# A two-stage kernel (windowed attention, then routed experts): fixed first tile per expert, 39 slots, expert steps written out, last two turns reordered

**Profiler page.** One profiled execution on the slowest core, in us unless ns is written; L12 is line 12 of the kernel. 1 busy time (PEld: TensorE's weight loads), 2 busy tenths in 40 slices (PEclk: granted clock), 3 DMA queues, 4 the chain that ended last, 5 costly groups with the idle time before them and its releaser, 6 DMA issues.

```text
span 304.3 us, 10486 instructions
## 1 busy us (share of the span) xinstructions
PE 250.2 (82%) x3407; PEld 211.0 (69%) x3408; DVE 206.4 (68%) x782; ACT 165.8 (54%) x412; POOL 133.2 (44%) x209
## 2 busy tenths in 40 slices
PE   7778999799999999999999999741069797898950
PEld 5556777688888777977888777621059686797940
DVE  7683789479889889689898698647225456364530
ACT  2452677178577586486675655310068676686720
POOL 8691023064355246246344443554003465466571
PEclk9675899599999999799999999955559999999995
DMA  6598989525635554454555600101233344244100
GB/s 214 175 246 219 336 242 248 136 74 123 154 110 129 119 149 100 104 147 104 120 146 153 144 21 20 37 35 71 51 91 100 106 109 130 71 121 132 48 34 0
DMA packets 65007, 37.04 MB, mean 122 GB/s; under 512 B 37294, under 2 KB 60082, under 8 KB 64704
## 3 DMA queue, kind: packets, MB, share of 16 engines
q1 hardware_dynamic: 62144, 30.07, 38.4%
q0 software_dynamic: 2816, 6.37, 5.8%
HBM read 20.60 MB, written 16.33 MB: 121 GB/s over the span
## 4 chain that ended last, share of the span: by engine, by line
PE 61%; DVE 13%; issue 8%; SPq 7%; DMA 3%; POOL 3%; ACT 1%; POOLq 0%; DVEq 0%; ACTq 0%
PE bank L848 10%; PE bank L647 8%; PE bank L610 5%; PE bank L829 4%; PE bank L630 3%; PE bank L634 3%; PE bank L834 3%; PE bank L584 3%; DMA k_t<-qk_terms 3%; PE bank L597 3%; PE bank L589 2%; SPq L384 2%; PE bank L678 2%; PE bank L664 2%; PE bank L671 2%
## 5 line engine op out<-in xcount | busy, mean ns | idle before, releaser
L561 POOL DMA_INDIRECT out<-o_rows,o_idx x40 | 39.3, 983 | 47.3 <-DVE o_idx L1376 39.6
L931 ACT ACTIVATE e_t<-bank,lne 128x512 f32<-128x512 f32 x64 | 42.1, 683 | 25.6 <-PE bank L634 25.5
L1091 DVE TENSOR_REDUCE negmax<-bank 128x8 bf16<-128x512 f32 x64 | 42.0, 685 | 7.2 <-PE bank L610 6.6
L533 POOL DMA_INDIRECT rows_by_expert<-rows,dest x32 | 32.4, 1012 | 19.8 <-POOL rows L521 13.8
L848 PE MATMUL bank<-t,g 128*128 128x128 f32 (+1 forms) x320 | 39.9, 279 | 0.0
L647 PE MATMUL bank<-v_t,e_t 128*64 128x18 f32 x1024 | 35.6, 212 | 2.3 <-ACT e_t L931 1.8
L848 PEld LDWEIGHTS bank<-t,g 128*128 128x128 f32 x320 | 37.3, 192 | 0.0
L647 PEld LDWEIGHTS bank<-v_t,e_t 128*64 128x64 f32 x1024 | 32.6, 138 | 4.7 <-ACT e_t L931 2.6
L630 PE MATMUL bank<-negmaxT,sel 128*128 128x128 bf16 x256 | 35.7, 225 | 0.0
L634 PE MATMUL bank<-q_t,k_t 128*128 128x64 f16 x512 | 35.7, 196 | 0.0
L634 PEld LDWEIGHTS bank<-q_t,k_t 128*128 128x128 f16 x512 | 32.5, 100 | 2.1 <-issue 0.3
(11 more groups left out here) (163 smaller groups left out, 582.9 us busy)
## 6 DMA issues: line engine op xcount, KB each, us to landing
qk_terms<-qk_hl SPq DMA_DIRECT2D x64, 128.0 KB, 2.3
in_rows<-rows_by_expert SPq DMA_DIRECT2D x40, 130.0 KB
q_t<-qk_terms SPq DMA_DIRECT2D x16, 256.0 KB
k_t<-qk_terms SPq DMA_DIRECT2D x64, 64.0 KB
w_in<-in_ffn SPq DMA_DIRECT2D x3, 768.0 KB, 6.1
rows_by_expert<-zeros SPq DMA_DIRECT2D x8, 130.0 KB, 2.8
x_all<-in_x SPq DMA_DIRECT2D x1, 1024.0 KB, 8.4
c_t<-in_ctx SPq DMA_DIRECT2D x1, 1024.0 KB, 9.5
```

What stands on the lines that cost most here:

```text
L533: nc.gpsimd.indirect_dma_start(by_expert, bass.IndirectOffsetOnAxis(ap=dest[:, r, i:i + 1], axis=0), rows[:, r, i, :], None).then_inc(scat ...
L561: nc.gpsimd.indirect_dma_start(out, bass.IndirectOffsetOnAxis(ap=o_idx[:, r, i:i + 1], axis=0), o_rows[:, r, i, :], None, bounds_check=TOK ...
L931: fn(e_t[:, i, hh].rearrange("p a b c -> p (a b c)"), ST[hh][:, :], ACT.Exp, bias=lne_col, scale=SCALE).then_inc(e_done[hh], 1)
L1091: v.tensor_reduce(negmax[:, i, 8 * hh:8 * hh + 8], A[hh][:, :].rearrange("p (a b) -> p a b", b=S), X, ALU.max, negate=True).then_inc(max_d ...
```

**Starting point.**

- median of 3 runs: 306.35 us
- profiled execution: 306.09 us, its span 304.3 us
- TensorE busy: 250.2 us (82%), mean granted clock 0.886
- VectorE, ScalarE, GpSimd busy: 206.4, 165.8, 133.2 us
- first matmul of the expert stage: at 220.0 us

**Reference program.**

```python
x = x + xattn(layernorm(x), ctx, ctx, Wq, bq, ..., Wo, bo)   # 16 heads of 8, window mask covers all 64 keys, softmax
n = layernorm(x)
h = layernorm(n) * ln_gamma + ln_beta
shared = silu(h @ sw1.T) @ sw2.T                 # sw1, sw2: weights quantised to -1, 0, 1 times a row scale
e, p = argmax, max of softmax(h @ router_w.T)    # one of 8 experts for each token
x = x + shared + p * (silu(h @ ew1[e].T) @ ew2[e].T)
```

**Modification.** The table covers only the second and later tiles of the experts: 31 slots (`LATER_SLOTS`). The first eight slots, two in each of the first four steps (`FIXED` = 4), are the first 128 rows of experts 0 to 7, at constant addresses and with constant experts. Their `valid` column comes from the counts. With 8 + 31 = 39 slots there are still 20 steps, and the last has one tile; all operations of that step are half as wide. SyncE, TensorE and ScalarE wait for the table only at step 4, VectorE before its first step as before. SyncE waits for the scatters first. All steps are written out. TensorE's step 0 has its first layer ahead of turn(1). ScalarE does one Silu on a column before its first step. In turn 16 the attention's transposes stand ahead of the routing of chunk 14 and the projection ahead of its counting, and ScalarE and VectorE follow; the transposes and the projection of chunk 15 use the score banks. In turn 17 the counts are three matmuls into another bank, behind `count`, and GpSimd's `add_seen` is left out. Two-part updates of one semaphore in `finish_rows` become one.

The diff, cut to its core. In order: sizes, banks, steps, SyncE, GpSimd, TensorE, ScalarE, VectorE.

```diff
-    SLOTS = -(-((TOKENS + EXPERTS * (TILE - 1)) // TILE) // 8) * 8
-    STEPS = SLOTS // 2
+    LATER_SLOTS = NT - 1
+    SLOTS = EXPERTS + LATER_SLOTS
+    STEPS = -(-SLOTS // 2)
+    FIXED = EXPERTS // 2
...
+        def attn_bank(c):
+            return M1 if c < NCH - 1 else ST[0]
+        def y_bank(c):
+            return M0 if c < NCH - 1 else ST[1]
...
-        def steps(eng, body):
-            for u in range(4):
-                body(u, u % ROWBUFS, u)
-            with eng.Fori(4, STEPS - 4 - (ROWBUFS - 1), ROWBUFS) as u:
-                for j in range(ROWBUFS):
-                    body(u + j, (4 + j) % ROWBUFS, 4 + j)
-            for u in range(STEPS - 4, STEPS):
-                body(u, u % ROWBUFS, u)
+        def tiles(u):
+            return range(min(2, SLOTS - 2 * u))
+        def landed(u):
+            return sum(16 * len(tiles(w)) for w in range(u % 2, u + 1, 2))
+        def steps(body):
+            for u in range(STEPS):
+                body(u, u % ROWBUFS, u % 2)
...
-            sp.wait_ge(tab_done, 1)
...
-                for i in range(2):
-                    row = sp.value_load(tab[0:1, 0, bass.ds(u * 2 + i, 1)], min_val=0, max_val=EXPERTS * TOKENS - TILE)
-                    sp.dma_start(in_rows[:, m, i, :], by_expert[bass.ds(row, TILE), :]).then_inc(rows_loaded[m % 2], 16)
-            steps(sp, body)
-            for r in range(2):
-                sp.wait_ge(out_stored[r], STEPS * 16)
+                if u == FIXED:
+                    sp.wait_ge(tab_done, 1)
+                for i in tiles(u):
+                    if u < FIXED:
+                        row = (2 * u + i) * TOKENS
+                        rows_of = by_expert[row:row + TILE]
+                    else:
+                        k = 2 * (u - FIXED) + i
+                        row = sp.value_load(tab[0:1, 0, k:k + 1], min_val=0, max_val=EXPERTS * TOKENS - TILE)
+                        rows_of = by_expert[bass.ds(row, TILE), :]
+                    sp.dma_start(in_rows[:, m, i, :], rows_of).then_inc(rows_loaded[r], 16)
...
-                if has(k - 2):
+                if has(k - 2) and k < NCH + 1:
...
+                if k == NCH:
+                    attend(c * 2 - 1, 1 - r, 1)
+                    turn_n2(c - 2, r, lambda: pe.wait_ge(attnT_ready, c - 1))
+                    for hh in range(2):
+                        pe.wait_ge(e_done[hh], NT)
+                    turn_attn(c - 1, 1 - r, nothing)
+                    route(c - 2, lambda: pe.wait_ge(dest_done, c - 2))
+                    proj_o(c - 1, nothing)
+                    count(c - 2, k, lambda: pe.wait_ge(shifted_done, c - 1))
+                    return
+                if k == NCH + 1:
+                    turn_n2(c - 2, r, lambda: pe.wait_ge(hT_ready, c - 2))
+                    route(c - 2, lambda: pe.wait_ge(dest_done, c - 2))
+                    pe.wait_ge(x2_done, c - 2)
+                    count(c - 2, k, lambda: pe.wait_ge(shifted_done, c - 1))
+                    for n, some in enumerate((seen[:, :], onehot_b[:, 0, :], onehot_b[:, 1, :])):
+                        last = mm(M0[:, 0:EXPERTS], ones_b[:, :], some, start=(n == 0), stop=(n == 2))
+                    last.then_inc(counts_done, 1)
+                    return
...
-            pe.wait_ge(seen_done, NCH)
-            pe.wait_ge(dest_done, NCH)
-            mm(M2[:, 0:EXPERTS], ones_b[:, :], seen[:, :], start=True, stop=True).then_inc(counts_done, 1)
...
             def experts_of(u):
-                return [pe.value_load(tab[0:1, 1, bass.ds(u * 2 + i, 1)], min_val=0, max_val=EXPERTS - 1) for i in range(2)]
-            def turn_h(u, m, k):
-                r = m % 2
-                pe.wait_ge(rows_loaded[m % 2], twos(u, m % 2, 0) * 2)
-                if k >= 2:
+                if u < FIXED:
+                    return [2 * u + i for i in tiles(u)]
+                if u == FIXED:
+                    pe.wait_ge(tab_done, 1)
+                return [pe.value_load(tab[0:1, 1, 2 * (u - FIXED) + i:2 * (u - FIXED) + i + 1], min_val=0, max_val=EXPERTS - 1) for i in tiles(u)]
+            def of_expert(w, e, c):
+                return w[:, e + 1, c, :] if isinstance(e, int) else w[:, bass.ds(e + 1, 1), c, :].rearrange("p a b -> p (a b)")
+            def turn_h(u, m, r):
+                pe.wait_ge(rows_loaded[r], landed(u))
+                if u == 1:
+                    pe.wait_ge(cnt_read, 1)
...
-            def body(u, m, k):
-                r = m % 2
-                if k + 1 < STEPS:
-                    turn_h(u + 1, (m + 1) % ROWBUFS, k + 1)
-                if k in (4, STEPS - 4):
-                    loaded[1 - r] = experts_of(u - 1)
+            def body(u, m, r):
                 loaded[r] = experts_of(u)
-                layer1(u, r, k, loaded[r])
-                if k >= 1:
-                    layer2(u - 1, 1 - r, k - 1, loaded[1 - r])
+                if u == 0:
+                    layer1(u, r, loaded[r])
+                if u + 1 < STEPS:
+                    turn_h(u + 1, (m + 1) % ROWBUFS, 1 - r)
+                if u >= 1:
+                    layer1(u, r, loaded[r])
+                    layer2(u - 1, 1 - r, loaded[1 - r])
             loaded = [None, None]
-            pe.wait_ge(tab_done, 1)
             turn_h(0, 0, 0)
...
+                if k == NCH:
+                    keep_attnT(c - 1)
...
-                if has(k - 1):
+                if has(k - 1) and k < NCH:
                     keep_attnT(c - 1)
...
-            def body(u, m, k):
-                r = m % 2
-                experts = [act.value_load(tab[0:1, 1, bass.ds(u * 2 + i, 1)], min_val=0, max_val=EXPERTS - 1) for i in range(2)]
-                if k + 1 < STEPS:
-                    keep_h(u + 1, 1 - r, k + 1)
-                silus(u, r, k, experts)
-            act.wait_ge(tab_done, 1)
-            keep_h(0, 0, 0)
-            steps(act, body)
+            def body(u, m, r):
+                experts = experts_of(u)
+                if u + 1 < STEPS:
+                    keep_h(u + 1, 1 - r)
+                silus(u, r, experts)
+            fn(warm[:, :], lne[:, :], ACT.Silu)
+            keep_h(0, 0)
+            steps(body)
...
+                if k == NCH:
+                    normalise2(c - 2, r)
+                    denominators(c * 2 - 1)
+                    dve.wait_ge(attn_turned, c - 2)
+                    divide(c * 2 - 1, 1 - r, 1)
+                    pick_top(c - 2)
+                    pick_shift(c - 2, k - 2)
+                    pick_rank(c - 2)
+                    pick_first(c - 2)
+                    pick_onehot(c - 2, k - 2)
+                    residual(c - 1, 1 - r, k - 1)
+                    moments2(c - 1, 1 - r)
+                    aggregate2(c - 1, k - 1)
+                    variance2(c - 1)
+                    gate_sum(c - 2)
+                    gate(c - 2, r)
+                    place_pick(c - 2)
+                    place_rows(c - 2, r)
+                    return
+                if k == NCH + 1:
+                    normalise2(c - 2, r)
+                    pick_top(c - 2)
+                    pick_shift(c - 2, k - 2)
+                    pick_rank(c - 2)
+                    pick_first(c - 2)
+                    pick_onehot(c - 2, k - 2)
+                    gate_sum(c - 2)
+                    gate(c - 2, r)
+                    place_pick(c - 2)
+                    place_rows(c - 2, r)
+                    return
...
-            then(v.tensor_tensor(cnt[:, :], M2[:, 0:EXPERTS], region8[:, :], ALU.subtract))
-            then(v.tensor_tensor(over[:], cnt[:, :].unsqueeze(2).to_broadcast([P, EXPERTS, NT]), thr[:], ALU.is_gt))
+            v.tensor_tensor(cnt[:, :], M0[:, 0:EXPERTS], region8[:, :], ALU.subtract).then_inc(cnt_read, 1)
+            dve.wait_ge(cnt_read, 1)
+            v.tensor_scalar(valid[:, 0:EXPERTS], cnt[:, :], part_no[:, 0:1], None, ALU.is_gt)
+            then(v.tensor_tensor(over[:], cnt[:, :].unsqueeze(2).to_broadcast([P, EXPERTS, NT - 1]), thr[:], ALU.is_gt))
```

More of the change, by code:

```diff
@@ L565, in _ @@
             pool.sem_inc(rows_free, ROWBUFS)
-            steps(pool, store_rows)
+            steps(store_rows)
         @block.tensor
@@ L656, in turn_attn @@
                 for i in range(2):
[L657 removed]
+                    last = tr(attn_bank(c)[:, i * P:(i + 1) * P], attn[:, r, i].rearrange("p a b -> p (a b)"), ident[:, :])
                 last.then_inc(attn_turned, 1)
@@ L663, in proj_o @@
                 for i in range(2):
-                    last = mm(M0[:, i * P:(i + 1) * P], attnT[:, i * P:(i + 1) * P], woT[:, :], start=True, stop=True)
+                    last = mm(y_bank(c)[:, i * P:(i + 1) * P], attnT[:, i * P:(i + 1) * P], woT[:, :], start=True, stop=True)
                 last.then_inc(y_done, 1)
@@ L828, in layer1 @@
                     for n, h in enumerate((h_hi, h_lo)):
-                        last = mm(F1[r][0][:, c * CH:(c + 1) * CH], t1[:, 0, c, :], h[:, r, :], start=(n == 0), stop=(n == 1))
```

(41 more changed lines are left out.)

124 lines of the change are left out of this document (62 added, 62 removed).

**Effect.** Run time went down by 5.6%.

The changed kernel takes 291.51 us (median of 4 runs, 290.12 to 296.99) against 308.13 for the kernel before beside it: ratio 0.944, 95% interval 0.932 to 0.956. Ratios and their intervals leave out runs more than 1.5% above the fastest of the same kernel. The profiled execution took 290.12 us with a span of 288.1, so 16.0 us less than the profiled one of before; 13.6 were forecast, and 292.6 us.

The account below looks back on a forecast made before the run. TensorE was taken to bound the steps, with a hole between the two stages. Gains 3.6 + 8.7 + 1.3 = 13.6 us off 306.09 gave 292.5, 292.7 beside the median; forecast 292.6 us, range 289.8 to 297.5.

Parts of the forecast that it names:

- Rival (d): Expert steps: newly fetched written-out code stops TensorE, 2.9 us per late block, 315.7 us with eight; chance 0.03.
- SyncE and the first loads: Start of the expert stage: loads no longer wait for table or its reads; turn(0) at 215.2, gain 4.8 us.
- The last turns: Turns 16 and 17, end of attention stage: reordering and new counts issue the last scatter earlier, gain 0.5 us.
- Rival (c): Start of expert stage: early start unused as VectorE's split stands behind the table; 1 to 3 us, chance 0.12.
- The steps: Thirteen expert steps: written out they take 2.94 us each, 38.2 instead of 46.93 us, gain 8.7 us.
- A jump back 2.9 too long: Expert loop, between its passes: the interval across the jump back counted as 2.9 us of the 8.7.
- Rival (a): Inside of the expert steps: table reads, not the loop, keep 3.22 us; 295.3 to 297.1 us, chance 0.12.
- The rule of fetch: Expert loop: taken branches stall, block borders mostly hidden; by it alone only jump, perhaps entry and exit, won, 6.0 us.
- From turn(0) to L2(0): First expert steps: step 0's first layer gains 6.3 us, partly given back by later turn(1); gain 3.6 us after clock.
- The clock: TensorE's first expert steps: rises to 2.4 GHz 4.1 us after unbroken work starts, at 225.5; costs 1.1 us.
- Rival (b): First expert steps: clock rises late; gain 1.2 instead of 3.6 us or half-speed steps, 295 to 297.5; chance 0.12.
- The end: Last expert step: one tile, so one of GpSimd's four last stores is gone, gain 1.3 us.

Follow-up runs that it names:

- a_tabfirst: Changed kernel with SyncE waiting for the table before its first load; end 97.70 us behind the last attend's first matmul instead of 95.64.
- a_turns: Changed kernel with turn 16 in the old order on TensorE, ScalarE and VectorE; end 95.23 us behind the last attend's first matmul, 95.64 in the changed kernel.
- b_out: Kernel before with all 20 steps written out and nothing else; 301.17 us against 306.17, ratio 0.983.
- b_reread: Kernel before with all steps written out but the additional table reads at steps 4 and 16 kept; intervals into these steps 4.69 and 4.28 us.
- a_turn1: Changed kernel with turn(1) ahead of the first layer of step 0; ratio 0.950, end 93.06 us behind the last attend's first matmul instead of 95.64.
- a_same: Changed kernel again, no edit; median 291.55 us, ratio 0.945 against the kernel before.
- a_best: Changed kernel with turn(1) ahead of step 0's first layer, eleven matmuls of zeros ahead of turn(0) and two behind it; 287.92 us, ratio 0.935.
- a_both: Changed kernel with seven matmuls of zeros ahead of turn(0), and turn(1) ahead of step 0's first layer; ratio 0.940.
- a_warm: Changed kernel with seven matmuls of zeros in TensorE's hole between the counts and turn(0); ratio 0.952.

**Why the prediction was right.**

**The forecast and its sum.** 292.6 us forecast, 291.51 measured, 0.4% apart; in the profiled execution 13.6 us forecast and 13.8 measured behind attend, as 3.5, 8.7 and 1.7 where the sum had 3.6, 8.7 and 1.3. Rival (d) did not occur: from L1(2) on no interval of the changed kernel is over 2.95 us, though twelve blocks of code arrived between 214 and 270 us. The range held the measured 291.5. The profiled execution took 290.12; without the 2.4 us ahead of attend it would be 292.5.

**SyncE and the first loads.** Right in size and cause: 4.8 us. Waiting for the table brings turn(0) back by 2.0 of them (a_tabfirst, 22.39). Of the other 2.8 us, 1.1 are a table that ends earlier (20.71 us behind attend before, 19.57 in a_tabfirst), and 1.7 the way from its end to turn(0), 4.48 us before and 2.82 in a_tabfirst, where the constant addresses need no table reads. The last turns' 0.5 (a_turns) is inside these and not added to them. The second load was issued 0.38 us behind the first (210.05 to 210.43 in the chain of waits), where I took 0.58. Rival (c) did not occur: the table ended at 211.88, the first h was there at 214.1.

**The steps.** 8.7 us, and b_out alone gives 8.0. The sum is right because it took the written-out step as measured; the division of the 8.7 us was wrong in one part. "A jump back 2.9 too long" is four table reads, as at the entry, and a jump: about 1.9 and 0.9 us. I had seen that the entry has four reads and not that each pass of the loop starts with them. The exit was 1.4 us too long and not 1.2, and the ten steps inside 2.5 and not 2.7 (3.22 us in the first pass, 3.17 in the second). So the pairs of extra reads at entry, step 10 and exit are some 5 of the 8.7 us (b_reread shows two of the three, 3.1 us; the third is read from the trace of the kernel before), the address arithmetic 2.5, by the times of the reads above, and the jump 0.9. No run has the loop without its extra reads, so the last two are worked out and not tried. b_reread's thirteen steps, 42.25 us, leave 4.7 to the 46.93; 0.9 more would be left without its own late intervals (3.63 us before L1(7), 3.16 before L1(14)). Rival (a) said that reads and not the loop make the inside long: it was wrong for fixed addresses, but in the loop the reads are what ends last. The rule of fetch (the Trainium skill, "Runtime: NRT & Kernel Launch", "Instruction fetch mechanics") has taken branches stall and straight code run on. The straight code agrees, with TensorE busy 38.25 of 38.25 us; for the stall at the jump no more than the 0.9 us are left. The forecast made 6.0 us of that rule, and rival (d)'s 2.9 us for a late block rested on the same reading.

**From turn(0) to L2(0).** L1(1) 3.7 us behind L1(0) where I had 3.9, and the clock at about 223.5, 4.6 us after L1(1) where I took 4.1: the two misses cancel to 0.1 us. That the order gives something back was right, and a_turn1 shows that it gives back more than it brings: L1(0) is no earlier for it (22.68 against 22.62), since the rows of turn(1) land before the first h is split. The step put the 1.5 us that L1(0) gains on its order and on the constant experts; the order has no part in it. In the kernel before turn(1) came 2.26 us behind turn(0), in a_turn1 1.15, as its load no longer waits for table reads; and 0.9 us lay between the end of turn(1) and L1(0), where the experts were read. No run separates the two.

**The clock.** Taken as one value it was right by luck. Between L1(1) and L1(2) lay 5.15, 2.95, 4.85 and 5.22 us in four profiles with this order (changed, a_turns, a_tabfirst, a_same), and 3.7 to 4.0 where TensorE had no hole before L1(1) (3.77, 3.83, 3.68, 3.90 in the kernels with the old start, 4.00 in a_turn1). Rival (b) was a real part of the spread, some 2 us wide, and I had it as a separate case of 0.12. Two times were also misread from the earlier trace rows: a clock of 0.85 in the us from 33 is a rise at 33.3, not 33.15, and 0.57 in that from 197 a fall at 197.1, not 197.4. Neither enters the sum.

**The end.** 1.3 us forecast. The last store began 10.1 us behind L1(18) instead of 11.5: 1.4; from L1(16) to the end it is 1.7. The step held GpSimd's 2.72 us a step against 2.94 and left out that a store must land before its buffer is filled again. In the changed kernel that cost nothing; in a_turns and a_best, where the steps ran earlier, it held the last store at 11.1 and 11.3 us behind L1(18).

**What was not forecast** are the 2.4 us ahead of attend in the first profile. They are within what profiles of unchanged attention code differ by. Behind attend the forecast's terms add up to the measured time to 0.2 us.

**What to carry to other kernels.**

Count from the last event that the edit can't touch: it took away a scatter of some 5 us and showed an effect of 0.5 us, though what lies behind the rise of the clock still scatters by 2 us. Before writing out a loop, look at the intervals of steps and not at the mean, and count in the trace what each interval does: here the one across the jump also had two more table reads, and they and not the jump were most of it. Whether a loop could keep those values without reading them again was not tried. And when an engine is fed late after a pause, ask both what it does first and at which clock. Beyond a better order, filling the hole brought L1(2) forward by 1.8 us and the end by 0.8 where the filling lasted until the real work (a_best); where it ended earlier (a_both) it was 0.6 us and nothing.

**What the runs showed of the hardware.**

The last attention matmuls started at 191.5 to 197.9 us in twelve profiles. The clock early on differs, but it does not explain this. TensorE between 20 and 30 us, in the changed kernel's first profile and then in a_same (busy, matmuls, clock):
```profile
20.00:30.00 10.00, 9.05 (x107) 0.89 0.93 228
```
```profile
20.00:30.00 10.00, 9.70 (x63) 0.50 0.92 226
```
The five profiles with 0.86 to 0.92 there have attend at 194.4 on average, and so have the seven with 0.50. The 5.4 us between these two open later: from 50 to 70 us the clock was 0.91 in the first and 0.74 in a_same, and TensorE waited 1.9 and 4.5 us there for a load of `k_t`. Why is open.

The Trainium skill's "TensorE: Matmul & The Clock Gate", Part 1, has sustained activity open the gate and its lack close it. The traces agree in kind. The seven zeros of a_warm opened it, and after 3 us with one turn of 0.44 us it closed at 217.0; in a_both it closed at 219.6, after 5.4 us with two turns; in a_best it stayed open through pauses of 0.3 to 0.4 us. When it rises again differed in profiles of the same order: 4.6, 4.8 and 4.0 us after L1(1) began (changed, a_same, a_tabfirst) and 0.3 us before it (a_turns).
